# Row work of the next batch moved to a later stage, and one clip over integers in place of eight over rows

## The chip, the cores and the metric

The kernel runs on one core of a Trainium2 chip. The metric is the time of one execution on the device in microseconds (us), and a version is judged by the median of its runs. The trace comes from one profiled execution and shows five engines: TensorE (PE, its weight loads PEld), VectorE (DVE), ScalarE (ACT), GpSimd (POOL) and the queue that issues DMAs (SP).

## The reference

The input is `x` (8 batches of 512 rows of 512 numbers) and a context of 8 x 1601 rows. A batch's rows are normalised, cross attention with 16 heads of 32 runs over the context, and the result is added with a gate; after that comes a routed feed-forward part with 32 experts. What matters here is that queries and output projection work on rows rounded to integers:

```python
def _qdq(x):
    s = jnp.maximum(jnp.max(jnp.abs(x), axis=-1, keepdims=True) / 127.0, 1e-08)
    return jnp.clip(jnp.round(x / s), -127.0, 127.0) * s
...
q = _qdq(x) @ _qdq(wq).T + bq          # x: the normalised rows
kv = cond @ wkv.T + bkv
attn = jax.nn.softmax(jnp.einsum('bnhd,bmhd->bhnm', q, k) * scale, axis=-1)
o = jnp.einsum('bhnm,bmhd->bnhd', attn, v).reshape(B, N, C)
out = _qdq(o) @ _qdq(wp).T + bp
...
x = x + jnp.tanh(g_xattn[0]) * xattn(layernorm(x), ctx)
x = x + jnp.tanh(g_ffn[0]) * ffn(layernorm(x))
```

## The kernel before, in words

**Stages.** The 16 heads of a batch are worked on in 4 groups of 4 heads (`GROUPS`, `GH`), and the 1601 context rows in 13 steps of 128 (`KT`). So the attention loop has 8 x 4 x 13 = 416 steps. It takes most of the span; a feed-forward part follows it.

**A step on TensorE** does the following. For each of the 4 heads j it multiplies scores (`scores_of`, L957) into one of two score banks (`SBANKS`). After each score come some tiles of other work, spread by `fill_after` (L165). After score 1 come the heads of the step before (`heads_of`, L973). After steps 4, 8 and 12 come sums (`sums_of`, L986). ScalarE turns each score bank into exponentials (`exp_of`, L1199), and score j of a step may only start when the exponential two before it has been read out. GpSimd adds up the exponentials of the other steps (L1723).

**The tiles of other work** prepare the next group and finish the last one (`fill_tiles`, L135). They go through a ring of four PSUM banks in a fixed order (`Ring`, L222): a tile can start only when the tile four before it has been read by ScalarE or VectorE. In all groups: key tiles `k` (the first two in step 0, two in step 1; ScalarE copies the high half, VectorE the low half, then SP issues the DMAs that stack them), and in steps 3 to 11 the 64 tiles `max` for the next group's row maxima (seven or eight a step; matmul L877, VectorE reduces each at L1422), then `maxT` in step 12. In group 0: the remaining value tiles `v` (`V_AT`, L48, matmul L838, bias add on VectorE L1395), and the last batch's output: turned integers `oiT` in step 9, output tiles `y` from step 10 on. In group 2: the next batch's context tiles `ctxT` (L828; ScalarE copies the high half at L1144, VectorE makes the low half at L1388). In group 3: value tiles of the next batch. A group's divided heads are turned (`oT`) in step 2 of a later group; those of group 0 in step 10 of group 1 (`LATE_HEADS`, L53), and VectorE copies them to rows and reduces them (`heads_out`, L1442).

**The row work** stands on VectorE and ScalarE at the end of a step, behind all tiles of that step in each engine's queue (`x_part`, `o_part`, `h_part`; L1109 on ScalarE, L1340 on VectorE). All of it runs in the order in which the code issues it. For the next batch's input rows the steps are counted from `NEXT_X` = 6 (L55), which is step 6 of group 1:

- statistics of two tiles at a time (`X_STATS`, L1347), then their aggregation;
- the standard deviation on ScalarE (L1087), which needs another table than the exponential, so a table is loaded before it and another behind it; it stands after the exponential of head 1;
- reciprocal and shift on VectorE (`X_RSTD`);
- normalising on ScalarE (`X_NORM`, L1093);
- the largest magnitude of a row on VectorE (`X_AMAX`, L1354), then scales and reciprocals (`X_SCALE`, L1279);
- rounding on ScalarE by adding a large constant (`X_ROUND`, L1100);
- a clip on VectorE over each float32 tile (`X_CLIP`, L1338);
- the integers in bf16 on ScalarE (`X_INT`, L1107). TensorE turns them (`xT`) ahead of step 0 of group 3, and the query tile follows.

The output rows of the last batch go the same way in group 0, from the scales on (`O_SCALE` to `O_INT`, L52), and the feed-forward part's normalising stands in group 1 (`H_STD`, `H_RSTD`, `H_NORM`).

Of the kernel before, what the change touches and what calls it, by code (L numbers as in the profile page):

```python
# [47 lines left out]
V_AT = {6: 1, 7: 2, 8: 4, 9: 5, 10: 7, 11: 8, 12: 10}  # L48
CTX_AT = [2, 2, 3, 4, 5, 6, 7, 8, 9, 10, 11, 12, 12]
X_STATS, X_STD, X_RSTD, X_NORM, X_AMAX, X_SCALE = (1, 2), 3, 4, (5, 6), {6: (0, 1), 7: (2,), 8: (3,)}, 8  # L50
X_ROUND, X_CLIP, X_INT = (9, 10), (10, 11), (11, 12)
O_SCALE, O_ROUND, O_CLIP, O_INT, O_TURN, Y_AT = 3, (4, 5), (5, 6), (7, 8), 9, 10  # L52
H_STD, H_RSTD, H_NORM, LATE_HEADS = 1, 2, (3, 4), 10  # L53
HALF_TILES = (range(TT // 2), range(TT // 2, TT))
FIRST_X, NEXT_X = 0, 6  # L55
# [79 lines left out]
def fill_tiles(b, g, kt):  # L135
# [150 lines left out]
def build(nc, x, ctx_in, g_xattn, g_ffn, wq, bq, wkv, bkv, wp, bp, gate_w, gate_bias, w1, w2, w3,  # L286
# [15 lines left out]
    with ctx:  # L302
# [188 lines left out]
        x_clipped = sem("x_clipped")  # L491
        o_clipped = sem("o_clipped")
# [60 lines left out]
        def _(sp):  # L553
# [129 lines left out]
            sp.wait_ge(x_quantised, B * TT)  # L683
# [52 lines left out]
        def _(pe):  # L736
# [75 lines left out]
            def tile(key):  # L812
# [28 lines left out]
                elif kind == "xT":  # L841
                    pe.wait_ge(x_quantised, (b + 1) * TT)
# [45 lines left out]
                elif kind == "oiT":  # L888
                    pe.wait_ge(o_quantised, (b + 1) * TT)
# [183 lines left out]
        def _(act):  # L1073
# [193 lines left out]
        def _(dve):  # L1267
# [66 lines left out]
            def clip_rows(src, tiles, ready, count, done):  # L1334

                for t in tiles:
                    dve.wait_ge(ready, count + t + 1)
                    V.tensor_scalar(src[:, t, :], src[:, t, :], ROUND + 127.0, ROUND - 127.0, ALU.min, ALU.max).then_inc(done, 1)  # L1338

            def x_part(b, at):  # L1340
# [19 lines left out]
                elif at in X_CLIP:  # L1360
# [460 lines left out]
```

## Time and profile before

| | us |
|---|---|
| median of 3 runs | 2885.84 (2882.84 to 2888.38) |
| the profiled execution, as timed | 2887.39 |
| its span, first to last instruction | 2885.3 |

| engine | busy us | share |
|---|---|---|
| TensorE | 2659.1 | 92% |
| VectorE | 1926.4 | 67% |
| GpSimd | 1884.3 | 65% |
| ScalarE | 1361.0 | 47% |

Shares are means over stages with different limits. The ends of matmuls are modelled, so a busy TensorE isn't TensorE at its peak. The time outside the span is 2.1 us. A row of the windows view gives a stretch of the span and its length, then for PE, PEld, DVE, ACT and POOL the busy time with the count of instructions, and last TensorE's granted clock (1.00 is its upper level), the DMA share and GB/s.

### The profile page before, as it was taken

To read this page: it belongs to the slowest core of one execution; us is meant where nothing else is said; L and a number is where in the kernel's file an instruction comes from. 1 tells how busy PE (TensorE), PEld (TensorE's weight loads), DVE (VectorE), ACT (ScalarE), POOL (GpSimd) and SP (SyncE) were. 2 spreads that over 40 slices of the span, in tenths; PEclk is the share of its full clock that TensorE was granted. 3 is DMA by queue.
4 is the path that set the end of the run, shared out by engine and by line. 5 is a ranking of instruction groups with operands and counts; after the bars stand their busy time and mean duration, and the time that the engine had idled before them with its cause. 6 is when DMAs were issued, how large, how long until landed. Compare 5 with 4: busy or idle time off the path is not lost.

```text
span 2885.3 us, 42836 instructions
## 1 busy us (share of the span) xinstructions
PE 2659.1 (92%) x14500; PEld 1119.5 (39%) x14540; DVE 1926.4 (67%) x3869; ACT 1361.0 (47%) x2436; POOL 1884.3 (65%) x1616
## 2 busy tenths in 40 slices
PE   6798999999989999999999899989999899999887
PEld 4333433333333333333433343333332344445666
DVE  5688678877886777778777867886775444442222
ACT  4156555645664566457555655664566311010111
POOL 1287777677678687867776777777769423234556
PEclk8999999999999999999999999999999999999999
DMA  4112112211221032113112111221112242325994
GB/s 148 33 49 56 26 38 78 58 37 25 82 60 47 13 94 61 38 27 93 40 38 78 53 29 38 78 58 26 36 57 63 81 139 80 132 66 174 323 262 74
DMA packets 146473, 215.55 MB, mean 75 GB/s; under 512 B 24857, under 2 KB 78105, under 8 KB 146257
## 3 DMA queue, kind: packets, MB, share of 16 engines
q1 hardware_dynamic: 130352, 195.92, 22.7%
q0 software_dynamic: 15904, 16.91, 3.2%
q8 instruction: 117, 1.92, 0.3%
q14 instruction: 100, 0.81, 0.1%
HBM read 126.49 MB, written 34.24 MB: 56 GB/s over the span
## 4 chain that ended last, share of the span: by engine, by line
PE 60%; DVE 14%; issue 9%; POOL 6%; DMA 6%; ACT 3%; SPq 1%; POOLq 0%; DVEq 0%; ACTq 0%
DVE piece_max L1422 9%; PE o_ps L973 9%; PE r_all L838 9%; PE s_ps L957 9%; PE r_all L867 8%; PE r_all L924 7%; PE r_all L877 6%; POOL prob_acc L1723 6%; DMA out_rows<-probs,slot_init 4%; PE r_all L942 4%; PE sum_ps L986 2%; ACT probs L1199 2%; PE r_all L1059 1%; PE sum_ps L994 1%; PE r_all L856 1%
## 5 line engine op out<-in xcount | busy, mean ns | idle before, releaser
L1723 POOL TENSOR_TENSOR prob_acc<-prob_acc,probs 128x512 f32<-128x512 f32 x1196 | 1495.6, 1285 | 222.9 <-ACT probs L1199 222.2
L1199 ACT ACTIVATE probs<-s_ps 128x512 f32<-128x512 f32 (+1 forms) x1664 | 935.9, 596 | 676.4 <-PE s_ps L957 616.2
L1422 DVE TENSOR_REDUCE piece_max<-r_all 128x1 f32<-128x400 f32 (+1 forms) x2048 | 1026.4, 566 | 84.5 <-PE r_all L877 79.7
L877 PE MATMUL r_all<-k_flat,q_stack 96*128 96x400 f16 (+1 forms) x2048 | 582.4, 338 | 91.6 <-DVE piece_max L1422 30.9
L957 PE MATMUL s_ps<-q_stack,k_flat 97*128 97x512 f16 (+1 forms) x1664 | 610.4, 386 | 14.9 <-ACT probs L1199 12.3
L973 PE MATMUL o_ps<-probs,v_sb 128*32 128x512 f32 (+1 forms) x3328 | 447.6, 610 | 2.3 <-ACT probs L1199 1.9
L957 PEld LDWEIGHTS s_ps<-q_stack,k_flat 97*128 97x128 f16 (+1 forms) x1664 | 159.2, 99 | 536.4 <-ACT probs L1199 367.2
L877 PEld LDWEIGHTS r_all<-k_flat,q_stack 96*128 96x128 f16 x2048 | 200.1, 98 | 370.5 <-DVE piece_max L1422 160.1
L1720 POOL COPY prob_acc<-probs 128x512 f32<-128x512 f32 x128 | 72.9, 613 | 410.3 <-ACT probs L1199 406.1
L1752 POOL DMA_INDIRECT slot_rows<-payload,slot x128 | 125.7, 982 | 234.7 <-DVE slot L1622 160.9
L924 PE MATMUL r_all<-probs,k_flat 128*128 128x512 f32 x448 | 197.9, 596 | 3.3 <-DVE sum_sb L1584 2.7
L1416 DVE SCALAR_TENSOR_TENSOR k_lo<-r_all,bk_col,k_hi 128x400 f16<-128x400 f32 (+1 forms) x128 | 81.1, 636 | 150.4 <-ACT k_hi L1154 150.0
L1395 DVE TENSOR_TENSOR v_sb<-r_all,bv_row 128x512 f32<-128x512 f32 (+1 forms) x97 | 67.1, 691 | 157.5 <-PE r_all L838 157.3
L1780 POOL DMA_INDIRECT out_rows<-probs,slot_init x64 | 99.8, 1559 | 78.5 <-DMA out_rows<-probs,slot_init 46.4
L1154 ACT ACTIVATE k_hi<-r_all,bk_col 128x400 f16<-128x400 f32 (+1 forms) x128 | 76.6, 598 | 138.4 <-PE r_all L867 135.2
L1457 DVE RECIPROCAL sum_sb<-sum_ps 128x512 f32<-128x512 f32 x32 | 107.5, 3358 | 44.5 <-PE sum_ps L994 44.5
L924 PEld LDWEIGHTS r_all<-probs,k_flat 128*128 128x128 f32 x448 | 83.0, 190 | 103.0 <-issue 98.5
L942 PE MATMUL r_all<-k_flat,probs 128*128 128x512 f32 x256 | 117.8, 607 | 1.7 <-DVE probs L1589 1.7
L1673 DVE TENSOR_SCALAR probs<-r_all,slot_init,tanhs 128x512 f32<-128x512 f32 x32 | 25.9, 810 | 131.0 <-DMA out_rows<-probs,slot_init 106.7
L838 PE MATMUL r_all<-wkv_hi,ctx_hi 128*128 128x512 f16 (+1 forms) x388 | 100.5, 381 | 9.9 <-DVE ctx_lo L1388 6.8
L867 PE MATMUL r_all<-ctx_hi,wkv_hi 128*128 128x400 f16 (+1 forms) x512 | 108.3, 333 | 0.0
L867 PE MATMUL r_all<-ctx_lo,wkv_hi 128*128 128x400 f16 (+1 forms) x512 | 107.8, 333 | 0.0
(250 smaller groups left out, 2793.6 us busy)
## 6 DMA issues: line engine op xcount, KB each, us to landing
k_flat<-k_hi SPq DMA_DIRECT2D x256, 100.1 KB, 2.2
ctx_raw<-in_ctx SPq DMA_DIRECT2D x96, 256.0 KB, 3.0
xin<-in_x SPq DMA_DIRECT2D x16, 1024.0 KB, 5.8
k_flat<-k_lo SPq DMA_DIRECT2D x128, 100.1 KB, 2.2
q_stack<-q_hi SPq DMA_DIRECT2D x256, 32.0 KB, 1.9
x_rows<-xin SPq DMA_DIRECT2D x8, 1024.0 KB, 4.8
h_rows<-work SPq DMA_DIRECT2D x8, 1024.0 KB, 5.1
v_sb<-x_rows SPq DMA_DIRECT2D x8, 1024.0 KB, 6.2
```

What stands on the lines that cost most here:

```text
L838: last = nc.tensor.matmul(ps[0:w, :], a[:, c, t * P:t * P + w], wt[:, 1, c, :], start=(n == 0), stop=(n == 3 * DC - 1))
L867: last = nc.tensor.matmul(ps[:, 0:w], wt[:, 0, c, g * P:(g + 1) * P], a[:, c, at:at + w], start=(n == 0), stop=(n == 3 * DC - 1))
L877: last = nc.tensor.matmul(ps[:, 0:w], q_stack[0:KSPLIT, g % 2, j, qt * P:(qt + 1) * P], k_stack[0:KSPLIT, g % 2, j, at:at + w], start=True ...
L924: last = nc.tensor.matmul(ps[:, :], wt[:, c, f * P:(f + 1) * P], hT[b][:, c, :], start=(c == 0), stop=(c == DC - 1))
L942: last = nc.tensor.matmul(ps[:, :], actT[:, f, t * P:(t + 1) * P], sd[:, f, :], start=(f == 0), stop=(f == FSC - 1))
L957: nc.tensor.matmul(s_ps[j % SBANKS][0:w, :], k_stack[:, g % 2, j, kt * P:kt * P + w], q_stack[:, g % 2, j, :], start=True, stop=True).then ...
L973: last = nc.tensor.matmul(o_ps[j * DH:(j + 1) * DH, :], v_sb[0:w, kt, h * DH:(h + 1) * DH], probs[0:w, slot, j, :], start=(kt == 0), stop= ...
L1199: nc.scalar.activation(probs[0:w, slot, j, :], s_ps[j % SBANKS][0:w, :], ACT.Exp).then_inc(probs_ready, 1)
L1422: V.reduce_max(piece_max[:, j * TT + qt, i:i + 1], ps[:, 0:PIECE[i]], X_AXIS).then_inc(free_of(*key), 1)
L1457: V.reciprocal(sum_sb[:, :], sum_ps[:, :]).then_inc(sums_inverted, 1)
L1723: last = G.tensor_tensor(prob_acc[:, j, :], prob_acc[:, j, :], probs[:, slot, j, :], ALU.add)
L1752: G.indirect_dma_start(out=slot_scr, out_offset=bass.IndirectOffsetOnAxis(ap=slot[:, t, k:k + 1], axis=0), in_=payload[:, t, k, :], in_off ...
```

## The change

`NEXT_X` goes from 6 to 11, so the input rows' work of the next batch runs from step 12 of group 1 on:

| work | before | after |
|---|---|---|
| statistics | group 1, steps 7, 8 | group 1 step 12, group 2 step 0 |
| standard deviation | group 1, step 9 | group 2, step 1 |
| reciprocal and shift | group 1, step 10 | group 2, step 1 |
| normalising | group 1, steps 11, 12 | group 2, steps 2, 3 |
| largest magnitude, four tiles | group 1 step 12 (two), group 2 steps 0, 1 | group 2, steps 3, 4, 5, 6 |
| scales | group 2, step 1 | group 2, step 6 |
| rounding | group 2, steps 2, 3 | group 2, steps 6, 7 |
| integers | group 2, steps 4, 5 | group 2, steps 7, 8 |
| clip | group 2, steps 3, 4 (float32, four tiles) | group 2, step 12 (bf16, all at once) |

For the output rows the scales go from step 3 to 4, the integers from steps 7, 8 to 6, 7, and four float32 clips in steps 5 and 6 become one over the bf16 integers in step 8. Clip and integers change places: the integers no longer wait for VectorE, and TensorE waits for the clip. In group 0 the value tiles of steps 7, 8 and 10 go to steps 8, 10 and 11; they come last among a step's tiles, and on VectorE their bias add comes after the row work of that step. Step 1's tiles are spread one head earlier. The late heads go from step 10 to step 12. In the last batch the clip stands after the first routing.

```diff
-V_AT = {6: 1, 7: 2, 8: 4, 9: 5, 10: 7, 11: 8, 12: 10}
+V_AT = {6: 1, 7: 2, 8: 4, 9: 5, 10: 8, 11: 10, 12: 11}
-X_STATS, X_STD, X_RSTD, X_NORM, X_AMAX, X_SCALE = (1, 2), 3, 4, (5, 6), {6: (0, 1), 7: (2,), 8: (3,)}, 8
-X_ROUND, X_CLIP, X_INT = (9, 10), (10, 11), (11, 12)
-O_SCALE, O_ROUND, O_CLIP, O_INT, O_TURN, Y_AT = 3, (4, 5), (5, 6), (7, 8), 9, 10
-H_STD, H_RSTD, H_NORM, LATE_HEADS = 1, 2, (3, 4), 10
+X_STATS, X_STD, X_RSTD, X_NORM, X_AMAX, X_SCALE = (1, 2), 3, 3, (4, 5), {5: (0,), 6: (1,), 7: (2,), 8: (3,)}, 8
+X_ROUND, X_INT, X_CLIP = (8, 9), (9, 10), 14
+O_SCALE, O_ROUND, O_INT, O_CLIP, O_TURN, Y_AT = 4, (4, 5), (6, 7), 8, 9, 10
+H_STD, H_RSTD, H_NORM, LATE_HEADS = 1, 2, (3, 4), KT - 1
-FIRST_X, NEXT_X = 0, 6
+FIRST_X, NEXT_X = 0, 11
@@ fill_tiles
-        tiles += [("v", b, t) for t in V_AT if V_AT[t] == kt]
         tiles += head_tiles(b - 1, GROUPS - 1) if kt == 2 else []
         tiles += [("oiT", b - 1, c) for c in range(DC)] if kt == O_TURN else []
         tiles += [("y", b - 1, t) for t in range(TT) if min(Y_AT + t, KT - 1) == kt]
+        tiles += [("v", b, t) for t in V_AT if V_AT[t] == kt]
@@ fill_after
+    if kt == 1:
+        return fill[-(-len(fill) * j // GH):-(-len(fill) * (j + 1) // GH)]
     return fill[len(fill) * j // GH:len(fill) * (j + 1) // GH]
@@ SP
-                        sp.wait_ge(x_quantised, (b + 1) * TT)
+                        sp.wait_ge(x_integral, (b + 1) * TT)
@@ PE
-                    pe.wait_ge(x_quantised, (b + 1) * TT)
+                    pe.wait_ge(x_quantised, b + 1)
@@ ACT
-                        integers(xin, tiles, x_clipped, b * TT, x_quantised)
+                        integers(xin, tiles, x_rounded, b * TT, x_integral)
@@ DVE
-            def clip_rows(src, tiles, ready, count, done):
-
-                for t in tiles:
-                    dve.wait_ge(ready, count + t + 1)
-                    V.tensor_scalar(src[:, t, :], src[:, t, :], ROUND + 127.0, ROUND - 127.0, ALU.min, ALU.max).then_inc(done, 1)
+            def clip_integers(ready, b, done):
+
+                dve.wait_ge(ready, (b + 1) * TT)
+                V.tensor_scalar(q_int[:, :, :], q_int[:, :, :], 127.0, -127.0, ALU.min, ALU.max).then_inc(done, 1)
...
-                for key in early_tiles(b, g, kt) + lead_tiles(b, g, kt) + fill_tiles(b, g, kt):
+                fill = fill_tiles(b, g, kt)
+                last = [key for key in fill if key[0] == "v"] if g == 0 and kt > 2 else []
+                for key in early_tiles(b, g, kt) + lead_tiles(b, g, kt) + fill[:len(fill) - len(last)]:
                     tile(key)
...
+                for key in last:
+                    tile(key)
...
-            for at in (O_SCALE,) + O_CLIP:
-                o_part(B - 1, at)
+            o_part(B - 1, O_SCALE)
...
             for part in routing:
                 part(0)
+            o_part(B - 1, O_CLIP)
```

## Rows read from the trace of the kernel before

**Rows 1.** The page, busy us by engine, share of the span.
```profile
PE 2659.1 (92%) x14500; PEld 1119.5 (39%) x14540; DVE 1926.4 (67%) x3869; ACT 1361.0 (47%) x2436; POOL 1884.3 (65%) x1616
```

**Rows 2.** Waits: who waited for whom, us in total, times, longest us.
```profile
PEld r_all L877 <- DVE piece_max L1422: 160.1, 403, 1.2
```

**Rows 3.** Windows, batch 3, groups 0 and 3: stretch, length, busy us by engine.
```profile
922.08:1002.59 80.51, 76.70 (x425) 28.96 (x426) 59.26 (x107) 39.52 (x70) 52.98 (x44) 1.00 0.11 28
...
1131.91:1197.49 65.58, 65.18 (x365) 25.14 (x365) 47.69 (x82) 32.20 (x58) 56.93 (x48) 1.00 0.14 32
```

**Rows 4.** Windows, group 1, steps 4 to 12: batch 6, then batch 7.
```profile
1844.76:1886.92 42.16, 38.69 (x219) 11.76 (x219) 38.54 (x80) 29.67 (x50) 34.52 (x29) 1.00 0.31 104
2120.23:2157.94 37.71, 37.06 (x218) 11.99 (x218) 33.54 (x66) 23.83 (x43) 32.87 (x27) 1.00 0.17 60
```

**Rows 5.** Windows, group 0 of batch 3: steps 4, 7, 8 and 11.
```profile
943.29:951.35 8.06, 6.84 (x33) 2.26 (x33) 6.55 (x14) 4.30 (x7) 6.59 (x6) 1.00 0.00 0
...
961.40:969.48 8.08, 6.79 (x33) 2.25 (x33) 6.78 (x13) 4.10 (x7) 8.08 (x7) 1.00 0.00 0
969.48:975.25 5.77, 5.77 (x33) 2.32 (x31) 4.16 (x8) 3.51 (x6) 2.59 (x3) 1.00 0.00 0
...
987.70:993.58 5.88, 5.11 (x26) 1.57 (x24) 5.57 (x12) 2.29 (x4) 4.73 (x4) 1.00 0.00 0
```

**Rows 6.** Timeline of VectorE, group 2 of batch 3: start, us, instruction.
```profile
1071.28 0.83 DVE L1460 TENSOR_TENSOR oT_sb<-oT_sb,sum_sb 128x512 f32<-128x512 f32 x1
...
1075.98 0.98 DVE L1279 TENSOR_SCALAR sx<-amax 128x4 f32<-128x4 f32 x1
...
1084.22 1.92 DVE L1338 TENSOR_SCALAR xin<-xin 128x512 f32<-128x512 f32 x2
...
1090.77 3.46 DVE L1422 TENSOR_REDUCE piece_max<-r_all 128x1 f32<-128x400 f32 x7
```

**Rows 7.** Timeline of VectorE and ScalarE, group 1 of batch 3, step 9.
```profile
1042.46 1.28 DVE L1347 BATCH_NORM_STATS2 stats<-xin 128x6 f32<-128x512 f32 x2
...
1044.19 0.30 ACT L1087 ACTIVATE std<-mv,eps 128x4 f32<-128x4 f32 x1 [0.44 <-DVE mv L1321]
1044.50 1.28 ACT L1199 ACT_TABLE_LOAD   x1
```

**Rows 8.** Timeline of ScalarE, group 2 of batch 3.
```profile
1074.09 0.60 ACT L1154 ACTIVATE k_hi<-r_all,bk_col 128x400 f16<-128x400 f32 x1 [1.11 <-PE r_all L867]
...
1083.47 1.52 ACT L1100 ACTIVATE xin<-xin,rounder,inv 128x512 f32<-128x512 f32 x2
...
1089.36 1.33 ACT L1107 ACTIVATE q_int<-xin,rounder 128x512 bf16<-128x512 f32 x2
```

**Rows 9.** Timeline of TensorE, group 2 of batch 3, start of step 3.
```profile
1078.16 0.52 PE L877 MATMUL r_all<-k_flat,q_stack 96*128 96x401 f16 x2 [0.60 <-DMA k_flat<-k_lo]
```

**Rows 10.** Windows: group 1 step 3 (batches 3, 6), group 2 steps 1, 7.
```profile
1015.54:1021.60 6.06, 4.94 (x20) 1.38 (x21) 2.28 (x5) 2.32 (x5) 6.06 (x6) 0.72 0.72 162
1840.28:1844.76 4.48, 3.37 (x20) 1.07 (x20) 2.08 (x5) 2.28 (x5) 4.48 (x4) 1.00 0.71 159
1067.75:1073.89 6.14, 6.14 (x41) 2.81 (x37) 5.33 (x4) 3.01 (x6) 5.85 (x7) 1.00 0.13 31
1098.11:1102.36 4.25, 3.81 (x25) 1.61 (x23) 4.16 (x9) 2.75 (x6) 4.25 (x5) 1.00 0.24 62
```

**Rows 11.** Timeline, group 2 of batch 3, step 12: VectorE, ScalarE, TensorE.
```profile
1124.14 1.18 DVE L1388 TENSOR_TENSOR ctx_lo<-r_all,ctx_hi 128x512 f16<-128x512 f32 x2 [2.26 <-ACT ctx_hi L1144]
...
1124.74 2.06 ACT L1163 COPY qT_int<-r_all 128x512 bf16<-128x512 bf16 x4
...
1127.26 0.81 PE L856 MATMUL r_all<-qT_int,wqT 128*128 128x512 bf16 x3 [0.47 <-ACT qT_int L1163]
```

**Rows 12.** Lines by form: a VectorE reduction; timeline: two float32 clips.
```profile
L1273 DVE TENSOR_REDUCE amax<-work 128x4 f32<-128x2048 f32 x1 | 2.3, 2279 | 0.0
...
957.93 0.75 DVE L1338 TENSOR_SCALAR work<-work 128x512 f32<-128x512 f32 x2
```

More of the change, by code:

```diff
@@ L490, in build @@
         o_rounded = sem("o_rounded")
-        x_clipped = sem("x_clipped")
-        o_clipped = sem("o_clipped")
+        x_integral = sem("x_integral")
+        o_integral = sem("o_integral")
         x_quantised = sem("x_quantised")
@@ L651, in _ @@
                     if g == 1 and b + 1 < B:
-                        sp.wait_ge(x_quantised, (b + 1) * TT)
+                        sp.wait_ge(x_integral, (b + 1) * TT)
                         if b:
@@ L681, in shared_weights_in @@
                 sp.dma_start(wt[:, :, :], src.rearrange("(c p) n -> p c n", p=P)).then_inc(shared_in, DMA)
-            sp.wait_ge(x_quantised, B * TT)
+            sp.wait_ge(x_integral, B * TT)
             sp.dma_start(xin[:, :, :], x_v[B - 1]).then_inc(x_again, DMA)
@@ L888, in tile @@
                 elif kind == "oiT":
-                    pe.wait_ge(o_quantised, (b + 1) * TT)
+                    pe.wait_ge(o_quantised, b + 1)
                     int_transposes(*key)
@@ L1101, in rounded, with integers @@
                                          bias=rounder[:, 0:1]).then_inc(done, 1)
-            def integers(src, tiles, ready, count, done):
+            def integers(src, tiles, rounded_already, count, done):
                 for t in tiles:
-                    act.wait_ge(ready, count + t + 1)
+                    act.wait_ge(rounded_already, count + t + 1)
                     nc.scalar.activation(q_int[:, t, :], src[:, t, :], ACT.Identity, bias=rounder[:, 1:2]).then_inc(done, 1)
@@ L1124, in o_part @@
                     if at == O_INT[half]:
-                        integers(work, tiles, o_clipped, b * TT, o_quantised)
+                        integers(work, tiles, o_rounded, b * TT, o_integral)
             def h_part(b, at):
@@ L1359, in x_part @@
                     dve.sem_inc(x_inv_ready, 1)
-                elif at in X_CLIP:
-                    clip_rows(xin, HALF_TILES[X_CLIP.index(at)], x_rounded, b * TT, x_clipped)
+                elif at == X_CLIP:
+                    clip_integers(x_integral, b, x_quantised)
             def o_part(b, at):
@@ L1369, in o_part @@
                     dve.sem_inc(o_inv_ready, 1)
-                elif at in O_CLIP:
-                    clip_rows(work, HALF_TILES[O_CLIP.index(at)], o_rounded, b * TT, o_clipped)
+                elif at == O_CLIP:
+                    clip_integers(o_integral, b, o_quantised)
             def h_part(b, at):
@@ L1469, in _ @@
                     x_part(0, key[2] - FIRST_X)
+                if key == ("ctxT", 0, KT - 1):
+                    x_part(0, X_CLIP)
             def left_values(t):
```

## The prediction

> **What bounds the kernel now.** I read the page first. TensorE is busy for 92% of the span, and no other engine comes near it [rows 1]. So only two things can change the time: TensorE's own work, which this change leaves alone, and the stretches in which TensorE waits. The list of waits names the largest cause inside the attention loop. TensorE's weight loads for the row maxima wait 160.1 us for VectorE's reductions, because the four tile banks are full [rows 2].
>
> Next I cut the trace into stages, at the first score product of each step. Group 0 of a batch takes 80.51 us with TensorE busy for 76.70, group 3 takes 65.58 with 65.18 [rows 3]. The stalls are therefore where row work stands: group 0 (output rows), groups 1 and 2 (input rows of the next batch). Batch 7 has no next batch, so its group 1 shows what the input rows cost there: steps 4 to 12 take 37.71 us, against 42.16 in batch 6 [rows 4].
>
> A bare maxima step has seven maxima. VectorE needs 3.46 us for them [rows 6], and that sets the step. With one value tile added TensorE sets it: 5.77 us for step 8 in [rows 5]. Any VectorE work in a bare step is paid for; beside a value tile about 2.3 us of it is free.
>
> **The change, part by part.** The sum is made on the profiled execution, 2887.39 us with its surroundings (span 2885.3), 1.55 above the median of the runs.
>
> *Group 0, seven batches (1 to 7).* Step 4 takes 8.06 and step 7 takes 8.08 us, where step 8, with the same tiles, takes 5.77 [rows 5]. The excess is the scale chain in step 4 and a clip in step 7. Both now stand ahead of the value tile's bias add on VectorE, so TensorE's value tile covers them. Step 4 comes to about 5.85 (-2.2). Step 7 loses its value tile and comes to 3.46 (-4.6). Step 11 gains one, and its output rows run under it: 5.77 + one product of .17 + an output tile of .85 = 6.8, against 5.88 (+.9). The new bf16 clip ends step 8, again ahead of a value tile. The heads' tile is now ahead of the value tile in step 2, which removes VectorE's late start; I count nothing for that. Against it stands the new spreading of step 1's tiles (below): +.6. Sum -5.2 a batch, **-36.4**. If the cover failed, only the idle 3.8 us a batch (80.51 - 76.70) would be the most to save.
>
> *Group 1.* Statistics, deviation, shift and normalising leave steps 7 to 12: batches 0 to 6, for which batch 6 stands, come to batch 7's time, 42.16 - 37.71 = 4.45 a batch [rows 4]. The late heads leave step 10 for step 12, where VectorE idles; I estimate .4 a batch for two passes of .6 to .7 us less the transposes, which move along. Sum 7 x 4.45 + 8 x .4 = **-34.4**. Two of the statistics go into step 12's idle time; behind them wait the next group's queries, which aren't needed before step 3.
>
> *Step 1's key tiles.* They now follow scores 0 and 2, not 1 and 3. So score 3 is issued after the last key tile, and on ScalarE that tile's copy (.60 [rows 8]) and then the exponential (about .6) come before score 1 of step 2 has its bank: TensorE waits about .85 us. Group 3 has nothing to absorb it: 7 x .85. In group 1, seven batches also have the output rows' square root there, now behind the key copy; the keys' landing slips by about .8: 7 x .83. Elsewhere it only replaces a wait for the key DMA, as the one of .60 in [rows 9]. Sum **+11.8**.
>
> *Group 2, seven batches (0 to 6).* Its steps now carry nearly all of the input rows' work.
> - Step 1: the last two statistics follow the division, which ends at 1072.11, 4.36 us into step 1 [rows 6, 10]. From the start of two statistics to the square root took 1.73 [rows 7]; so the root starts at 4.3 + 1.7 = 6.0, ends at 6.3, and the exponential's table is back at 7.7. Queued behind it on ScalarE are the exponential of score 2 (8.3), the key copy, and the exponential of score 3 (9.4). TensorE wants those two banks at 6.2 and 6.5. It waits 2.1 and .8; a step later the key DMA's wait (.60) is gone, and VectorE meets step 3 earlier by about as little as .2. Net +2.1.
> - Steps 3 to 6: three reductions of about .64 (the pace of a statistic [rows 7]) stand where four clips took 1.92 [rows 6] and some .75 as in [rows 12]: -1.1 with the gaps between.
> - End of step 6: VectorE has a last reduction and the scale chain (.98 [rows 6] and .2 for the reciprocal), 1.8 us after its last tile. ScalarE waits for it, rounds two tiles (1.5 [rows 8]), and only then runs score 0's exponential. TensorE, which can be four banks ahead, wants that bank 1.3 us after VectorE's last tile and gets it at 4.0. At the end of step 7 two integer and two rounding passes, 1.3 + 1.5 us [rows 8], do this again (1.4). VectorE works its backlog off during half of it, so steps 7 and 8 take 12.6 us where two steps of 4.25 took 8.5 [rows 10]: +4.1.
> - Step 12: TensorE's turning of the integers started before the last context tiles were split. It now follows VectorE's clip, which follows those. The clip is not in the trace. One f32 reduction over 128x2048 takes 2.28 [rows 12], an upper bound; one f32 tile, a quarter of the elements, goes at .38 (.75 for two [rows 12]), a lower bound. I take .75, two f32 tiles being as many bytes. Then the four copies of [rows 11] end at 1128.5, not 1126.80: +1.7 (+3.2 at the upper bound).
>
> Sum 2.1 - 1.1 + 4.1 + 1.7 = 6.8 a batch, **+47.6**.
>
> By the Trainium skill (VectorE: DVE Perf Modes, "Mode 4×_2P — both tricks at once") a 16-bit operation with one source in SBUF makes four results a cycle; an estimate of 2048 / 4 / .96 GHz = .53 us would lower the sum by 1.5 us. No run so far shows it.
>
> *TensorE's clock.* In step 3 of group 1 TensorE waits for the key DMA. In batch 3 it was then granted the lower level (1.2 of 2.4 GHz) for part of the step, .72 on average, and the step took 6.06; in batch 6 it stayed at 1.00 and took 4.48 [rows 10]. So a wait of that kind costs 1.58 where the clock falls. Group 2 gets two such waits a batch, 14 in all, longer than that one. Bounds are 0 and 14 x 1.58 = 22; I take half, **+11**.
>
> *Ends.* In the last batch VectorE no longer clips before the routing, so TensorE's wait for it there goes; some 2 us: **-2**.
>
> The sum is -36.4 - 34.4 + 11.8 + 47.6 + 11 - 2 = -2.4: 2885.0 for the profiled execution, **2883 us** for the median. The gain of some 71 us is as good as its control rows; the toll of some 70 is worked out, and is where I expect to err.
>
> **The rivals.**
> *The clock stays up and ScalarE keeps pace.* Then the 11 us go, and of steps 7 and 8 only VectorE's own 1.9 us stays: 2883 - 11 - 7 x 2.2 = 2857; with one of the two about 2870. For it: ScalarE is busy for only 2.75 of 4.25 us in step 7 [rows 10]. Against it: its queue is in order, and the exponentials stand behind the waiting rounds.
> *ScalarE's queue sets the pace (slower).* If VectorE is already empty when the roundings end, the waits of 2.7, 1.4 and another 1.3 in step 9 add to VectorE's 1.9 in place of overlapping with it: 7.3, not 4.1, a batch, +22: 2905. It turns into a loss once group 2 costs 0.4 us a batch more than I say. For it: every ScalarE wait starts from VectorE's end of a step. Against it: the four banks hold two us of reductions.
> *The cover in group 0 is thin.* Only the idle time is saved there: 7 x (5.2 - 3.8) = 10 more, 2893.
> *A table load with a drain.* The Trainium skill (ScalarE: Activation LUTs, "What ACT_TABLE_LOAD costs") gives a switch of tables 2.66 us with its drain. Here the load takes 1.28 and the root starts at once; the next load follows it .01 later [rows 7]. The trace disagrees. By the rule, the square root's two loads in group 2 would cost 2.8 more a batch, 2903; I give it under 2 in 100, inside the slower case.
>
> **How the numbers follow.** Forecast .45 (own range 2872 to 2894), the faster rival .29, the slower .20, the thin cover .06. About 0.2%, 5.8 us, is what can be told from no change. The forecast's own range splits .12 faster, .25 same, .08 slower; the thin cover .01 and .05; the other two go whole to their sides, but for .02 of each that fall into the same. Faster .39, same .30, slower .31. The range leaves out the far half of each outer rival: 2859 to 2906.
>
> **What would show it.** Group 1 at 37 us in steps 4 to 12, and group 0 at about 75, are the safe part. In group 2: step 2 at 6 us or more with a wait of about 2 us for the exponential; steps 7 and 8 near 6 us each, with ScalarE's rounding late; the turned integers released by the clip. The clock falling after these waits shows in the windows. I am wrong if group 2's steps 7 and 8 stay near 4.25 us (then faster), or if group 0 stays near 80.

## The result and the profile after

The changed kernel takes 2898.01 us (median of 6 runs, 2894.90 to 2901.08), the kernel before 2886.88 (6 runs beside them, 2882.84 to 2891.69). The ratio is 1.0037, with a 95% interval of 1.0026 to 1.0048: slower by 11 us, where 2883 was forecast, 3 us under the kernel before. The range (2859 to 2906) holds the result, but the time went the other way; slower had been given .31.

The page of the changed kernel, busy time by engine as in [rows 1]:

```profile
PE 2663.2 (92%) x14500; PEld 1135.9 (39%) x14540; DVE 1893.8 (65%) x3821; ACT 1364.5 (47%) x2436; POOL 1883.5 (65%) x1616
```

VectorE has 33 us less to do, and the kernel is slower. The list of waits shows where it waits now (engine and line, whom it waited for: us in total, times, longest):

```profile
PEld s_ps L959 <- ACT probs L1201: 479.9, 677, 2.9
...
PEld r_all L879 <- DVE piece_max L1423: 85.5, 257, 0.4
```

TensorE's weight loads wait 75 us less for VectorE's maxima than in [rows 2]. For ScalarE's exponentials they wait 113 us more (367.2 in the kernel before). A weight load can wait while a product still runs, so not all of this is lost time: the score products themselves waited 66.9 us for exponentials, and 12.3 in the kernel before. The wait was taken off one engine and put on another.

Next the stages, changed minus before, each cut at the first score product of its steps as in [rows 3 to 5]:

| part | predicted, us | measured, us |
|---|---|---|
| ahead of the attention loop | 0 | +3.5 |
| group 0 | -36.4 | -30.1 |
| group 1, with its share of step 1's tiles | -28.6 | -25.4 |
| group 2, with the clock | +58.6 | +59.2 |
| group 3 (step 1's tiles) | +6.0 | +5.8 |
| behind the loop | -2 | -3.3 |
| sum | -2.4 | +9.7 |

Windows of the changed kernel: batch 3's group 0 as a whole and its steps 4, 7, 8 and 11; group 1's step 12; group 2's steps 1, 2, 7, 8 and 12; group 3; then steps 4 to 12 of group 1 in batches 6 and 7.

```profile
932.11:1008.62 76.51, 74.86 (x425) 29.19 (x426) 58.41 (x104) 39.09 (x70) 52.62 (x44) 1.00 0.12 30
...
953.64:960.00 6.36, 6.21 (x33) 2.33 (x32) 5.75 (x14) 3.30 (x6) 5.58 (x5) 1.00 0.00 0
970.05:973.52 3.47, 3.47 (x21) 1.12 (x20) 3.47 (x9) 3.42 (x7) 3.47 (x4) 1.00 0.00 0
973.52:979.88 6.36, 6.20 (x32) 2.27 (x32) 6.16 (x12) 3.80 (x7) 6.36 (x6) 1.00 0.00 0
992.33:999.93 7.60, 7.14 (x38) 2.99 (x37) 7.46 (x15) 2.25 (x4) 4.98 (x4) 1.00 0.00 0
1056.75:1065.51 8.76, 7.70 (x49) 3.01 (x50) 6.13 (x13) 3.48 (x7) 5.50 (x5) 1.00 0.00 0
1069.51:1077.77 8.26, 6.21 (x41) 2.71 (x37) 6.29 (x9) 5.44 (x9) 5.20 (x6) 1.00 0.14 35
1077.77:1083.40 5.63, 5.05 (x25) 2.44 (x26) 2.26 (x5) 2.97 (x6) 5.24 (x5) 0.70 0.52 120
1101.96:1109.54 7.58, 5.18 (x26) 2.24 (x23) 6.27 (x13) 4.47 (x8) 5.17 (x6) 0.79 0.13 36
1109.54:1114.94 5.40, 5.39 (x25) 1.87 (x24) 3.42 (x7) 5.10 (x9) 2.27 (x2) 0.67 0.15 49
1128.53:1141.92 13.39, 9.98 (x79) 5.16 (x77) 5.72 (x11) 6.65 (x14) 3.77 (x4) 1.00 0.00 1
...
1141.92:1208.32 66.40, 65.25 (x365) 25.11 (x365) 47.79 (x82) 32.30 (x58) 56.98 (x48) 1.00 0.13 32
...
1855.68:1894.50 38.82, 37.52 (x218) 12.04 (x219) 34.49 (x70) 24.22 (x43) 34.98 (x29) 1.00 0.34 112
2132.37:2171.20 38.83, 37.54 (x219) 12.04 (x219) 33.81 (x68) 24.23 (x43) 34.99 (x29) 1.00 0.19 64
```

Against [rows 3 to 5] the gains are there: group 0 went from 80.51 to 76.51, and steps 4 to 12 of group 1 now take the same in batch 6 as in batch 7, which has no input rows. But batch 7 itself went from 37.71 to 38.83; that control has grown. Group 2 of batch 3 went from 68.16 to 76.41, and in three of its steps TensorE was granted a lower mean clock (0.70, 0.79, 0.67).

The instructions behind group 2's cost, batch 3 of the changed kernel (start, us, instruction, idle before it and whom it waited for), in three excerpts: the root in step 1 on ScalarE and VectorE, the rounding in steps 6 and 7, and the clip in step 12.

```profile
1073.78 1.27 DVE L1348 BATCH_NORM_STATS2 stats<-xin 128x6 f32<-128x512 f32 x2
...
1073.07 1.28 ACT L1089 ACT_TABLE_LOAD   x1
1075.51 0.30 ACT L1089 ACTIVATE std<-mv,eps 128x4 f32<-128x4 f32 x1 [1.16 <-DVE mv L1323]
1075.82 1.28 ACT L1201 ACT_TABLE_LOAD   x1
1077.12 0.60 ACT L1201 ACTIVATE probs<-s_ps 128x512 f32<-128x512 f32 x1
...
1077.77 0.39 PE L959 MATMUL s_ps<-q_stack,k_flat 97*128 97x512 f16 x1 [2.05 <-ACT probs L1201]
...
1104.80 1.52 ACT L1102 ACTIVATE xin<-xin,rounder,inv 128x512 f32<-128x512 f32 x2 [2.05 <-DVEq L1360]
1106.22 1.06 ACT L1201 ACTIVATE probs<-s_ps 128x512 f32<-128x512 f32 x2
...
1106.85 0.61 PE L959 MATMUL s_ps<-q_stack,k_flat 97*128 97x512 f16 x1 [1.98 <-ACT probs L1201]
...
1133.57 0.68 DVE L1339 TENSOR_SCALAR q_int<-q_int 128x2048 bf16<-128x2048 bf16 x1
...
1134.31 1.07 PE L796 MATMUL r_all<-identb,q_int 128*128 128x128 bf16 x16 [2.13 <-DVE q_int L1339]
```

Each one is as forecast: the root 6.0 us into step 1 and its table back at 7.6; the rounding late, with the exponentials behind it; the turning of the integers released by the clip.

### The profile page after: what moved, and what is told of

Its sections match the earlier page's. It is cut to its first block, busy times and chain, and to the rows that moved or that the text cites. A ratio compares the mean times of both kernels' runs of the same rounds, so it can differ in the third digit from the quotient of the medians.

```text
span 2895.0 us, 42788 instructions
## 1 busy us (share of the span) xinstructions
PE 2663.2 (92%) x14500; PEld 1135.9 (39%) x14540; DVE 1893.8 (65%) x3821; ACT 1364.5 (47%) x2436; POOL 1883.5 (65%) x1616
## 3 DMA queue, kind: packets, MB, share of 16 engines
q8 instruction: 117, 1.92, 0.3%
## 4 chain that ended last, share of the span: by engine, by line
PE 64%; DVE 13%; issue 6%; DMA 6%; ACT 6%; POOL 4%; SPq 1%; POOLq 0%; DVEq 0%; ACTq 0%
PE o_ps L975 11%; PE s_ps L959 10%; DVE piece_max L1423 8%; PE r_all L869 8%; PE r_all L840 8%; PE r_all L926 7%; PE r_all L879 7%; DMA out_rows<-probs,slot_init 4%; PE r_all L944 4%; POOL prob_acc L1730 3%; ACT probs L1201 3%; PE sum_ps L988 2%; PE r_all L1061 1%; PE sum_ps L996 1%; PE r_all L858 1%
## 5 line engine op out<-in xcount | busy, mean ns | idle before, releaser
L959 PE MATMUL s_ps<-q_stack,k_flat 97*128 97x512 f16 (+1 forms) x1664 | 623.3, 389 | 69.7 <-ACT probs L1201 66.9
L879 PE MATMUL r_all<-k_flat,q_stack 96*128 96x400 f16 (+1 forms) x2048 | 574.7, 339 | 34.6 <-DVE ctx_lo L1389 18.4
L975 PEld LDWEIGHTS o_ps<-probs,v_sb 128*32 128x32 f32 (+1 forms) x3328 | 66.0, 108 | 107.6 <-issue 67.4
```

The lines of the kernel that those rows point to most:

```text
L879: last = nc.tensor.matmul(ps[:, 0:w], q_stack[0:KSPLIT, g % 2, j, qt * P:(qt + 1) * P], k_stack[0:KSPLIT, g % 2, j, at:at + w], start=True ...
L959: nc.tensor.matmul(s_ps[j % SBANKS][0:w, :], k_stack[:, g % 2, j, kt * P:kt * P + w], q_stack[:, g % 2, j, :], start=True, stop=True).then ...
L975: last = nc.tensor.matmul(o_ps[j * DH:(j + 1) * DH, :], v_sb[0:w, kt, h * DH:(h + 1) * DH], probs[0:w, slot, j, :], start=(kt == 0), stop= ...
```

## The experiments

All are the changed kernel with one thing altered, unless said otherwise; differences are to its 2898.0 us (medians) or to its trace.

**Where the input rows stand.**

```diff
-X_STATS, X_STD, X_RSTD, X_NORM, X_AMAX, X_SCALE = (1, 2), 3, 3, (4, 5), {5: (0,), 6: (1,), 7: (2,), 8: (3,)}, 8
-X_ROUND, X_INT, X_CLIP = (8, 9), (9, 10), 14
-FIRST_X, NEXT_X = 0, 11
+X_STATS, X_STD, X_RSTD, X_NORM, X_AMAX, X_SCALE = (1, 2), 3, 4, (5, 6), {6: (0, 1), 7: (2,), 8: (3,)}, 8
+X_ROUND, X_INT, X_CLIP = (9, 10), (11, 12), 14
+FIRST_X, NEXT_X = 0, 6
```

> The changed kernel, with only the input rows' work put back to where it stood (statistics from group 1 step 7 on, the root, the normalising, the rounding and the integers each with their old distances); the one bf16 clip, the late heads and group 0 stay as changed. Changed kernel: 2898.0 us; kernel before: 2886.9. Theory (the toll of group 2 is what turned the change into a loss): group 2 falls from 76.4-77.0 to about 67.5 in batches 0 to 6 (-62), group 1 rises by about 4.4 a batch (+31), the first score comes 3.5 earlier: about 2864, faster than both. Rival (the place costs only what the prediction's sum said, -34.4 + 47.6 + 11 = 24): 2874. Rival (the loss sits in the new clip or the new spreading of step 1, not in the place): no gain, about 2898.

Measured: 2855.94, ratio to the kernel before 0.9892 (0.9875 to 0.9908). That is 42 us less, more than theory. The traced execution took 2865.6. In it group 2 fell by 10.0 to 10.6 in five batches (66.4 in batch 3) and less in two, where the clip took long (last section); group 1 rose by 3.4 in five of seven and by 5.7 and 5.8 in two, where the clock fell. The move, with the new distances between its parts, turned a gain of 1.1% into a loss of 0.4%. The prediction's own price for the move (+24) was too small, in part because it counts in gains that it also had without the move: the cheaper clip (-1.1 a batch) and the late heads (-3.2).

**The rounding, one step later.**

```diff
-X_ROUND, X_INT, X_CLIP = (8, 9), (9, 10), 14
+X_ROUND, X_INT, X_CLIP = (9, 10), (11, 12), 14
```

> The changed kernel, with the rounding one step after the scale chain in place of in its step, and the integers two steps later. Theory (ScalarE's in-order queue: rounding that waits for VectorE's scale holds back the exponentials, TensorE then waits 2 us and its clock falls): steps 7 and 8 of group 2, which cost 4.5 us a batch more than before, lose about 2.5 of it, no half-clock stretch is left at step 7, and the prologue gets back some 3 us: 2877. Rival (VectorE's last reduction and scale chain set steps 7 and 8, whatever ScalarE does): the two steps stay, 2895.

Measured: 2876.06, 0.9962 (0.9948 to 0.9976), -22. Steps 7 and 8 of its group 2, batch 3:

```profile
1091.29:1096.82 5.53, 4.44 (x26) 1.50 (x23) 5.25 (x12) 2.97 (x6) 5.53 (x6) 1.00 0.18 49
1096.82:1101.06 4.24, 3.90 (x25) 1.54 (x23) 4.23 (x9) 3.88 (x7) 1.88 (x2) 1.00 0.24 62
```

7.58 and 5.40 became 5.53 and 4.24, at the full clock in all seven batches. The first theory holds: 3.2 of the 4.5 us a batch were ScalarE's queue and the clock behind it; the 1.3 that stay go to VectorE's reduction and scale chain. The part ahead of the loop gained 1.5, not 3.

**The root, one step later.**

```diff
-X_STATS, X_STD, X_RSTD, X_NORM, X_AMAX, X_SCALE = (1, 2), 3, 3, (4, 5), {5: (0,), 6: (1,), 7: (2,), 8: (3,)}, 8
+X_STATS, X_STD, X_RSTD, X_NORM, X_AMAX, X_SCALE = (1, 2), 4, 4, (5, 6), {6: (0, 1), 7: (2,), 8: (3,)}, 8
```

> The changed kernel, with the square root, the normalising and the first two reductions one step later (root in step 2 of group 2). Theory (in step 1 the root waits for statistics that stand behind the division, so score 0 of step 2 waits 2.05 us for its bank): that wait goes, with the half-clock stretch behind it: step 1 -2.1, step 2 -1.4 a batch, 7 x 3.5 = 24: 2874. Rival (the wait moves along: the two table loads of 1.28 and the root hold back the exponentials of step 2 just as long): step 1 loses 2.1 and step 2 or 3 gains it, 2898.

Measured: 2896.73, no gain; the rival holds. Step 1 lost 2.2, steps 3 and 5 gained 1.3 to 2.7 and 0.6. Timeline of ScalarE and TensorE, batch 3:

```profile
1076.95 1.28 ACT L1089 ACT_TABLE_LOAD   x1
1078.25 0.30 ACT L1089 ACTIVATE std<-mv,eps 128x4 f32<-128x4 f32 x1
1078.56 1.28 ACT L1201 ACT_TABLE_LOAD   x1
...
1080.51 0.39 PE L959 MATMUL s_ps<-q_stack,k_flat 97*128 97x512 f16 x1 [1.36 <-ACT probs L1201]
```

The root no longer waits for statistics, and still 2.9 us go by from the first load to the next exponential. TensorE waits for that a step later.

**The root left out** (input rows of later batches only).

```diff
-                nc.scalar.activation(std[:, :], mv[:, :, 1], ACT.Sqrt, bias=eps[:, :]).then_inc(done, 1)
+                root = ACT.Identity if ready is x_var_ready and count > 1 else ACT.Sqrt
+                nc.scalar.activation(std[:, :], mv[:, :, 1], root, bias=eps[:, :]).then_inc(done, 1)
```

> The changed kernel, with the input rows' square root of batches 1 to 7 taken as a plain copy of variance plus eps (so ScalarE changes no table in step 1 of group 2; the rows are then scaled wrongly). It measures what the root's two table loads cost. Theory (the exponential behind the root waits for VectorE's late statistics and then for the second load of 1.28): the wait of 2.05 shrinks to .75, and with the shorter wait the half-clock stretch in step 2 goes, as in the run with the filled wait: 7 x (1.3 + 1.6) = 20: 2878. Rival (the late statistics alone make the wait; the loads are hidden behind them): 2898.

Measured: 2877.49, 0.9965 (0.9952 to 0.9978), -20.5: the first theory, within a microsecond. ScalarE and TensorE, batch 3:

```profile
1065.60 0.30 ACT L1090 ACTIVATE std<-mv,eps 128x4 f32<-128x4 f32 x1 [2.45 <-DVE mv L1324]
1065.80 0.58 ACT L1202 ACTIVATE probs<-s_ps 128x512 f32<-128x512 f32 x1
...
1066.43 0.39 PE L959 MATMUL s_ps<-q_stack,k_flat 97*128 97x512 f16 x1 [0.61 <-ACT probs L1202]
```

The wait of 2.05 is 0.61; step 1 lost 1.43 and step 2 1.57 in each of the seven batches.

**A wait filled with useless work.**

```diff
+                    for c in range(2 * DC if (g, i) == (GROUPS - 1, PIECES - 1) and b + 1 < B else 0):
+                        nc.tensor.matmul(ps[:, 0:w], wkv_hi[:, 0, c % DC, g * P:(g + 1) * P], ctx_hi[:, c % DC, at:at + w],
+                                         start=(c == 0), stop=(c == 2 * DC - 1))
                     n = 0
```

> The changed kernel, with work added: in batches 0 to 6 TensorE makes the first four products of group 2's last key tile twice over beforehand (eight more matmuls of 128x400, some 1.4 us in step 1, all overwritten by the real tile). They fill most of the 2.05 us in which TensorE waits for ScalarE's exponential behind the square root; the exponential itself should come at the same time. Theory (the wait makes the clock fall, and the half-clock stretch costs beyond the wait): the wait shrinks to some .7, no half-clock stretch in step 2, step 2 loses 1.4 although work was added: 7 x 1.4 = 10: 2888. Rival (the stretch costs nothing by itself, since TensorE waits for other engines there anyway): 2898. Rival (the added work delays the key tile's copy and with it ScalarE): +1.4 x 7, 2908.

Measured: 2884.96, 0.9989 (0.9980 to 0.9999): 13 us faster with more to do. TensorE, batch 3, then step 2:

```profile
1065.41 1.52 PE L867 MATMUL r_all<-ctx_hi,wkv_hi 128*128 128x400 f16 x8
...
1069.87 0.39 PE L962 MATMUL s_ps<-q_stack,k_flat 97*128 97x512 f16 x1 [0.69 <-ACT probs L1204]
```

```profile
1069.87:1073.92 4.05, 3.47 (x24) 1.98 (x25) 2.26 (x5) 2.89 (x6) 4.03 (x4) 1.00 0.45 101
```

Step 1 took as long as before (8.26), and step 2 4.05 in place of 5.63, at 1.00 in all seven batches. So 1.58 a batch, 11 of the 13 us, is what the lower clock cost, and not the wait. The run with the clip earlier (below) shows the same without added work: in its batches 2 and 6 the wait was again 2.05 and 2.04, the clock stayed at 1.00, and step 2 took 4.05 and 4.06.

**The spreading of step 1's tiles.**

```diff
-    if kt == 1:
-        return fill[-(-len(fill) * j // GH):-(-len(fill) * (j + 1) // GH)]
```

> The changed kernel, with the old spreading of step 1's key tiles (after scores 1 and 3). Theory (score 3 is late because the key copy stands ahead of its exponential): group 3 loses .83 a batch (7 batches, -5.8), group 1 about .6 a batch (-4), group 2 nothing, since the root's wait is later than the copy's: 2888. Rival (the new spreading is what keeps TensorE's clock up in step 3 of group 1, where the kernel before fell to half clock in batches 1, 3, 5 and 7): the stretches are back, +1.6 x 4, net -4: 2894.

Measured: 2882.73, 0.9986 (0.9976 to 0.9996), -15.3; in the trace -13.1. Step 2 of group 2 and group 3, batch 3:

```profile
1071.15:1074.72 3.57, 3.47 (x25) 1.98 (x25) 2.55 (x5) 2.79 (x6) 3.55 (x3) 1.00 0.32 74
1133.30:1198.88 65.58, 65.17 (x366) 25.15 (x366) 47.70 (x82) 32.17 (x58) 56.93 (x48) 1.00 0.14 32
```

Group 3 is back at its time in the kernel before (65.57 here) in all seven batches. Group 0 loses 0.6 in batches 1 to 7, but gains 2.1 in batch 0, whose step 3 is at the lower clock again (0.73). Group 1: -0.6 in five batches, +1.0 in two whose step 3 is at the lower clock again (0.72); the rival had four such batches. Group 2, for which "nothing" was expected, gave 6.9: in four of the seven batches step 2 stays at 1.00 here.

**The clip, one step earlier.**

```diff
-X_ROUND, X_INT, X_CLIP = (8, 9), (9, 10), 14
+X_ROUND, X_INT, X_CLIP = (8, 9), (9, 10), 13
```

> The changed kernel (2898.0 us), with the bf16 clip of the input rows' integers in step 11 of group 2 in place of step 12; the integers are there since step 8. Theory (in step 12 the clip stands behind the last context tiles on VectorE, and TensorE's turning of the integers waits for it): step 12 loses the 1.67 that it gained, and in batches 1, 4 and 6 the .6 of a half-clock stretch too: 7 x 1.67 + 3 x .6 = 13.5: 2884.5. Rival (VectorE sets step 11 too, so .7 is paid there): -7 x 1.0 - 1.8: 2889. Rival (the turning waits for the context tiles, not for the clip): 2898.

Measured: 2881.95, 0.9976 (0.9967 to 0.9986), -16. Step 12 lost 1.4 to 2.0 in every batch (-11.8 in sum); the rest is clock in steps 2 and 7. GpSimd and VectorE, then TensorE, batch 3:

```profile
1121.06 4.96 POOL L1730 TENSOR_TENSOR prob_acc<-prob_acc,probs 128x512 f32<-128x512 f32 x4
...
1123.85 2.73 DVE L1339 TENSOR_SCALAR q_int<-q_int 128x2048 bf16<-128x2048 bf16 x1
...
1126.63 1.41 PE L796 MATMUL r_all<-identb,q_int 128*128 128x128 bf16 x16 [0.73 <-DVE q_int L1339]
```

TensorE waits 0.73 for the clip, where it waited 2.13. That is less than an earlier clip should bring, because the same instruction now took 2.73 us (more on that in the last section).

**Group 0 as before** (one clip kept).

```diff
-V_AT = {6: 1, 7: 2, 8: 4, 9: 5, 10: 8, 11: 10, 12: 11}
+V_AT = {6: 1, 7: 2, 8: 4, 9: 5, 10: 7, 11: 8, 12: 10}
-O_SCALE, O_ROUND, O_INT, O_CLIP, O_TURN, Y_AT = 4, (4, 5), (6, 7), 8, 9, 10
+O_SCALE, O_ROUND, O_INT, O_CLIP, O_TURN, Y_AT = 3, (4, 5), (7, 8), 8, 9, 10
...
-                last = [key for key in fill if key[0] == "v"] if g == 0 and kt > 2 else []
+                last = []
```

> The changed kernel, with group 0 as before: the value tiles at their old steps and ahead of the row work on VectorE, the scale of the output rows in step 3, the integers in steps 7 and 8; one bf16 clip of the output rows stays, in step 8. Theory (value tiles moved ahead of or beside VectorE's row work cover it): group 0 rises from 76.5 to about 80.5 less the three to four float32 clips that are no longer there in step 7 (their pair took about .75 in the kernel before, and step 7 kept only this one): between +3.2 and +4.0 a batch, 7 batches, +22 to +28: 2920 to 2926. Rival (the single bf16 clip made most of group 0's gain, not the order and place of value tiles): under +10, at most 2908.

Measured: 2922.71, +24.7; 3.5 a batch. Order and place of the value tiles, with scale and integers at their steps, made most of group 0's gain, as predicted: in the trace 24.6 of 30.1 us. Of the 5.5 left, 2.1 are the first batch's and 0.5 a batch the one clip and the rest. Steps 4, 7 and 8 of its group 0, batch 3:

```profile
958.87:966.92 8.05, 6.82 (x32) 2.26 (x32) 6.55 (x14) 4.30 (x7) 6.58 (x6) 1.00 0.00 0
...
976.98:983.34 6.36, 6.21 (x32) 2.33 (x32) 4.94 (x11) 4.05 (x7) 6.36 (x6) 1.00 0.00 0
983.34:989.11 5.77, 5.77 (x32) 2.33 (x31) 4.15 (x8) 3.52 (x6) 3.94 (x4) 1.00 0.00 0
```

Here step 7, with a value tile behind a bare step 6, takes 6.36; step 8, with the same tiles behind step 7, takes 5.77. In the changed kernel step 8 stands behind a bare step, and takes the 6.36. The price of such a step depends on the step before it.

**The late heads in step 10 again.**

```diff
-H_STD, H_RSTD, H_NORM, LATE_HEADS = 1, 2, (3, 4), KT - 1
+H_STD, H_RSTD, H_NORM, LATE_HEADS = 1, 2, (3, 4), 10
```

> The changed kernel (2898.0 us), with the late heads of group 0 back in step 10 of group 1. The prediction held that the move to step 12 saves .4 us a batch. By that: +3, 2901. Against it stands batch 7, whose group 1 carries no input rows before or after: its steps 10, 11 and 12 came out -.43, -.40 and +1.68. By that the move costs .85 a batch, since in step 12 the transposes and both passes stand between the last maxima and the next queries: -6.8, 2891.

Measured: 2885.75, -12.3; in the trace, of an execution of 2892.4, -4.4. Steps 10, 11 and 12 of group 1 changed by +.43, +.40 and -1.68 in all eight batches: the second theory, -6.8 in sum. The rest of the trace's difference is clock in groups 1 and 2 (+2.4 and -4.6) and 4.6 more ahead of and behind the loop; why the median gained 12 isn't shown. Step 12, batch 3:

```profile
1059.48:1066.56 7.08, 6.93 (x46) 2.49 (x45) 5.79 (x11) 2.94 (x7) 4.69 (x4) 1.00 0.00 1
```

7.08 in place of 8.76, with TensorE idle for 0.15 us, not 1.06.

**Mixed and mended versions.** First the old place and the old spreading together:

> The changed kernel with the input rows' work put back to its old place (the run that took 2855.9 us) and the old spreading of step 1's key tiles: left of the change are group 0's order, one bf16 clip in place of eight float32 ones, and the late heads. Theory (the place and the spreading are losses, and independent of each other): group 3 -.83 x 7, group 0 -.6 x 7 and +2 in batch 0, groups 1 and 2 about -.5 x 7 each: some -13: 2843, 1.5% under the kernel before. Rival (the old spreading brings back half-clock stretches in step 3 of group 1, up to four of 1.6): 2849.

Measured: 2851.27, 0.9868 (0.9852 to 0.9885). Group 1's step 3 fell to the lower clock in six of eight batches, so the rival's 2849 was nearer than 2843.

Then the place in group 2, with the three collisions taken out (the old spreading, and the line below):

```diff
-X_ROUND, X_INT, X_CLIP = (8, 9), (9, 10), 14
+X_ROUND, X_INT, X_CLIP = (9, 10), (11, 12), 13
```

> The changed kernel with the input rows left in group 2, and three things mended together: the rounding one step after the scale chain (alone -22), the old spreading of step 1's key tiles (alone -15), the clip in step 11 (alone -16). Theory (the place in group 2 is not what costs; the three collisions are, each by itself): 2898 - 53 = 2845, as fast as the run with the old place and the old spreading, 2851. Rival (they share one cover, or a stretch of half clock turns up behind another wait): 2860 to 2870, and the old place stays better.

Measured: 2854.74, 0.9887 (0.9869 to 0.9904). They don't add up to 53 but to 43, between theory and rival; the place is as good as the old one within the spread of the runs. Group 2 of batch 3, first in the version with the old place, then in this one:

```profile
1049.22:1115.79 66.57, 60.61 (x386) 25.92 (x386) 54.45 (x96) 45.28 (x84) 47.57 (x40) 1.00 0.24 63
```

```profile
1047.03:1117.51 70.48, 61.67 (x386) 25.70 (x386) 59.27 (x106) 50.82 (x91) 47.19 (x40) 1.00 0.22 60
```

Group 2 is still 3.9 dearer, most of it in step 1 with the root, and group 1 some 3.3 cheaper. What remains is an exchange at par.

Last, that version with `NEXT_X` = 10 and the late heads in step 10:

> The mended version (2854.7 us: rounding later, old spreading, clip earlier) with all of the input rows' work one step earlier (from group 1 step 11 on, so that the last two statistics stand in step 12 and the root in step 0 of group 2, ahead of the division) and the late heads back in step 10. Known part: the heads, -.85 a batch (-6.8). Theory (in group 2 the root is dear because its statistics stand behind the division; in step 0 they don't): steps 1 and 2 of group 2 lose the 2.6 to 2.9 a batch by which they exceed those of the version with the old place, some -18, and step 11 of group 1, where VectorE sets the pace, pays 1.3 for two statistics, +9: 2854.7 - 6.8 - 18 + 9 = 2839. Rival (as in the run with the root one step later, the two table loads hold back exponentials wherever they stand in group 2, and the wait moves along into steps 0 and 1): 2854.7 - 6.8 + 9 = 2857.

Measured: 2850.46, 0.9882 (0.9866 to 0.9899). The rival's mechanism holds, with the wait now at the end of step 0 (TensorE, batch 3):

```profile
1048.49 1.10 PE L957 MATMUL s_ps<-q_stack,k_flat 97*128 97x512 f16 x2 [1.85 <-ACT probs L1199]
```

Step 0 gained 1.92 and step 1 lost 0.7 to 2.4. The statistics cost nothing in step 11 of group 1, against what both theories said. The clip, a step earlier too, took 1.39 us and made step 11 of group 2 longer by 1.2 in all seven batches; neither theory had that. The three versions at 2850 to 2855 can't be told apart; all beat both kernels by about 1% or more.

## Why the prediction was wrong

The sum came out 12.1 us too low: 6.3 of it in group 0, 3.5 ahead of the loop, 3.2 in group 1, and -0.9 in the rest.

**Group 2 (+58.6 with the clock; +59.2) was right in mechanism; its size agrees because two misses cancel.** The mechanism with the largest risk was the one that held. Step 1's root (+2.1), steps 7 and 8 (+4.1, without the clock) and step 12 (+1.7) came out, clock included, at +3.4 for steps 1 to 3, +4.5 and +1.7 to 2.3. But the lower clock is 1.5 of the 3.4 (filled wait). In steps 7 and 8 it is 1.3 of the 4.5: step 7 took 6.31, not 7.58, in two batches of the run with the filled wait, where the clock stayed at 1.00. And it is 0.6 of the 2.3. So the clock took some 22 us, not 11, and the rest of the toll is some 37 us, not 47.6. The runs with the root left out, the rounding later and the clip earlier each take away the part that was put down to them. The bf16 clip, taken at .75, took .68 in step 12. By the Trainium skill (VectorE: DVE Perf Modes, "Mode 4×_2P — both tricks at once") the estimate was .53; the measured .68 lies between the two.

**Group 0 (-36.4; -30.1) failed in the control row.** Steps 4 and 8 were priced from a step 8 of 5.77 that stood behind a step with a value tile. In the changed kernel both stand behind bare steps, where VectorE is still reducing: 6.36 each, +.5 and +.6 a batch. Step 11 came to 7.60, not 6.8. The first batch's gain (-2.1, a lower-clock stretch in its step 3 that went) was in no term. Of the rivals, "the cover in group 0 is thin" (3.8 a batch, 2893) came nearest in number: 4.0 were saved. It is near in number only: it has all of TensorE's idle time saved and nothing more, and 1.65 of the 3.8 us are still there.

**Group 1 (-28.6; -25.4) failed in the late heads.** The sum had -.4 a batch for them; batch 7 and the run with the heads back show +.85. Steps 10 and 11 became shorter by .83, step 12 longer by 1.68. With a second tile to spread in step 12, `fill_after` puts the tile of the row maxima behind score 1 and not behind score 3. TensorE gets to it ahead of VectorE and waits, and the heads' transposes (.60) come on top. Batch 3:

```profile
1058.54 0.28 PE L884 MATMUL r_all<-ident,row_max 128*16 128x128 f32 x1 [0.88 <-DVE row_max L1427]
```

The run with the heads back has that tile behind score 3 and no such wait. The two passes do fall into idle time of VectorE, as predicted, but that time comes behind the maxima. This is 10 us of error over eight batches. It was half hidden by a gain which the sum didn't have: four lower-clock stretches in step 3 (batches 1, 3, 5 and 7, from 0.72 to 0.75) are gone, 4 x 1.58. The new spreading goes with it: in the five traces with the old one 21 of 40 such steps were below 1.00, in the nine with the new one 5 of 72.

**Step 1's tiles (+11.8) were priced right in group 3**, .83 against .85. In group 1 they came to .56, not .83, where no clock fell, and the stretches that they saved there and in batch 0 were counted at nothing. That nothing happens to them in group 2 isn't borne out by the run with the old spreading, though that run's 6.9 there is mostly clock, and which batches it strikes shifts from run to run.

**The clock (+11) was wrong in count.** A fall cost the 1.58 of the sum in step 2 (filled wait), about 1.3 in step 7 and 0.6 in step 12. But step 2 was at 0.70 in all seven batches, step 7 at about 0.8 in all seven and step 12 at 0.88 in three, not in half of fourteen; and the stretches saved in group 1 weren't counted.

**Ahead of the loop (0; +3.5) a step was missing.** The collision of steps 7 and 8 stands there too. ScalarE rounds the first batch's rows ahead of a context tile's high half, TensorE waits for that tile's low half, and its clock falls (0.56 from 48.92 to 51.94; four products took 1.03 in the kernel before). ScalarE, then TensorE:

```profile
46.07 1.50 ACT L1102 ACTIVATE xin<-xin,rounder,inv 128x512 f32<-128x512 f32 x2
...
48.92 1.86 PE L840 MATMUL r_all<-wkv_hi,ctx_hi 128*128 128x512 f16 x4 [2.68 <-DVE ctx_lo L1389]
```

VectorE, behind the clip, waits for TensorE's value tile, so the weights' quantising starts at 53.62, not at 49.70. With the rounding one step later TensorE's wait is 0.28 and the quantising starts at 50.23, yet the first score came only 1.5 earlier. In the twelve profiles of the experiments it came between 122.2 and 128.0, against 121.9 in the one of the kernel before; how much of the 3.5 is spread wasn't settled.

Of the rivals ahead, "ScalarE's queue sets the pace" (2905) named the engine, but group 2 cost only .1 a batch more than the sum, so it didn't decide. The table load with a drain is out, though the row that it was read from shows .44 us of idle time ahead of the root, put down to VectorE. In the run with the root one step later nothing else is waited for: the first load ends at 1078.23, the root starts at 1078.25, and the exponential stands right behind the second load.

## What to carry to other kernels

Take a control row with its neighbours: the same tiles cost 5.77 or 6.36 us by what the step before left in the banks. Look at the terms of a sum that fits, too: group 2's came out within a microsecond with two terms off by ten each. When work moves to an engine that was free, look at the instruction behind it in that queue: moving a rounding out of the step of the scale that it needs took 22 us off here. And price a change of table where it lands, since each place in group 2 paid for the root.

## What the runs showed of the hardware

More work made the kernel faster: eight matmuls a batch in a wait took 13 us off, 11 of them because TensorE then kept its upper clock in step 2. After the wait of 2.05 us it fell in all seven batches of the changed kernel; after waits of 0.6 to 0.7 (the filled wait, the root left out) in none of fourteen. The length of a wait doesn't settle it alone: with the clip earlier the same wait (2.05) left the clock up in two of seven batches, and with the old spreading it was 2.44 in batch 3, where the clock stayed up, and the clock fell in three of the seven.

One instruction, the bf16 clip over 128x2048, took from 0.68 to 3.28 us. In step 12 of the changed kernel, with GpSimd idle, it is 0.68; in group 0 beside GpSimd 1.30. In the version with the old place, batch 4 and then batch 3 (GpSimd, VectorE):

```profile
1362.73 4.96 POOL L1730 TENSOR_TENSOR prob_acc<-prob_acc,probs 128x512 f32<-128x512 f32 x4
...
1091.94 6.62 POOL L1730 TENSOR_TENSOR prob_acc<-prob_acc,probs 128x512 f32<-128x512 f32 x5
```

```profile
1364.95 3.28 DVE L1339 TENSOR_SCALAR q_int<-q_int 128x2048 bf16<-128x2048 bf16 x1
...
1095.40 0.80 DVE L1339 TENSOR_SCALAR q_int<-q_int 128x2048 bf16<-128x2048 bf16 x1
```

The long one ends at 1368.23, 0.54 after GpSimd's last addition (1367.69); the one with the clip a step earlier ends 0.56 after it (1126.58 and 1126.02). The Trainium skill (SBUF — State Buffer, "SBUF: two separate sides") says that VectorE's two-port modes and GpSimd share a pair of ports which one instruction holds to its end while the other is blocked. These times agree, and so does batch 3: there the clip got in among five additions, which took 6.62 us, .42 more than at the pace of the four. Why the long clips waited until the string of additions was over, and this one didn't, no run shows; none took GpSimd's additions away. The two batches with 3.28 (2 and 4) are those whose group 2 took 71.7 and 69.5 us in the version with the old place, not 66.4.
